# A new issue order at the warp's end, in the attention and in the first layer's output

### What is the reference?

```python
# L0: Gram matrix of shifted rows, used as a 7-tap filter over t2; plus two depthwise convolutions
t2 = conv(x, w2, (0, 1)); t3 = einsum('nakhw,nbhw->nakb', t1, x) / sqrt(h * w)
t8 = conv(x, w8, (4, 4), dilation=(2, 2), groups=c)          # 25 taps
t10 = einsum('nakb,nakhw->nbhw', p9w * p6w * t3, t4) / sqrt(c * 7)
out = t8 - (t10 - t7)
# L1: linear attention, once over qkv ("base"), once over a 5x5 aggregate of it ("agg")
vk = einsum('bhdn,bhen->bhde', v, k)                          # v has a row of ones
out = einsum('bhde,bhen->bhdn', vk, q)
out = out[:, :, :-1] / (out[:, :, -1:] + ATT_EPS)             # numerator / denominator
out = conv2d(out, w_proj) * inv + bias
# L2: offsets = conv3x3(x); x is sampled bilinearly at grid + offsets (the warp)
# L3: cosine similarity of every pixel with 4 pooled centres, argmax, gather and scatter, 1x1 conv
sim = sigmoid(beta + alpha * einsum('bmc,bnc->bmn', cn, xn))
```

### What was edited?

No instruction of the computation is added or dropped; their order changes on all three engines, and the normalizations' scale is split in two parts. `gn3`'s statistics move from the end of `body` to the start of the next `head`, so that on TensorE and ScalarE `heads(p, 0)` and the last turn and vk of `body` stand ahead of them. VectorE takes `l1_kv(v, 1)` and `heads(v, 0)` right after L3's moments, the two variances (`var_of`) back to back, and `heads(v, 1)` before `l3_means`. The first two numerators of `l1_att` come ahead of `l3_dots`, and two `l3_norm` follow each later part where one did. The denominators' uses of the `pa` ring are renumbered for this. In L0 TensorE turns the Gram matrix ahead of `l2_off(v, 0, 0)`; VectorE adds l0_out's first block ahead of `l2_step(v, 0)`, the second and third right after it, and two taps and the statistics come between those and the last block. The taps are spread anew: two fewer stand ahead of `l0_gram`.

```diff
@@ -76,9 +76,9 @@
 PA_L1 = PA_TURNS + 2 * len(BLOCKS)
 PA_BASE = PA_L1 + NCH + KVR
 PA_DEN = PA_BASE + NCH * (4 + TURNS)
-DEN_USE = (PA_DEN - TURNS + 1, PA_DEN + 6)
+DEN_USE = (PA_DEN - TURNS + 1, PA_DEN + 2)
 NB = len(BLOCKS)
-NUM_USE = (PA_DEN + 1, PA_DEN + 3, PA_DEN + 6, PA_DEN + 8)
+NUM_USE = (PA_DEN + 2, PA_DEN + 4, PA_DEN + 6, PA_DEN + 8)
 PA_ATT = PA_DEN + 2 + 2 * NB
 ATT = [("num", 0), ("num", 1), ("proj", 0), ("num", 2), ("proj", 1), ("num", 3), ("proj", 2), ("proj", 3)]
 PA_USES = PA_ATT + 2 * len(ATT)
...
@@ -922,13 +921,14 @@
 
             def head(p, v, u):
 
-                if v is not None:
+                if u is not None:
+                    gn3(u)
+                if p is not None:
+                    gn0(p)
+                if v is not None:
+                    heads(v, 1)
                     att_base(v, 0)
                     att_base(v, 1)
-                if p is not None:
-                    gn0(p)
-                if v is not None:
-                    heads(v, 1)
                 if u is not None:
                     l3_centres(u)
                 if v is not None:
@@ -936,21 +936,21 @@
                     att_base(v, 3)
                 if u is not None:
                     l3_through(u)
+                if v is not None:
+                    l1_att(v, 0, 2)
+                if u is not None:
                     l3_dots(u)
-                    for g in range(6):
+                    l3_norm(u, 0)
+                g = 1
+                for k in range(2, len(ATT)):
+                    if v is not None:
+                        l1_att(v, k, k + 1)
+                    if u is not None:
                         l3_norm(u, g)
-
-                def between(k):
-                    if u is not None and k >= 1:
-                        l3_norm(u, 5 + k)
-
-                if v is not None:
-                    l1_att(v, between)
-                elif u is not None:
-                    for k in range(len(ATT)):
-                        between(k)
-                if u is not None:
-                    for g in range(5 + len(ATT), 2 * NJ + 1):
+                        l3_norm(u, g + 1)
+                    g += 2
+                if u is not None:
+                    for g in range(g, 2 * NJ + 1):
                         l3_norm(u, g)
                 rounds = l0_convs(p) if p is not None else None
                 if p is not None:
@@ -975,11 +975,10 @@
                     l3_out(u, 0, NCH)
                 if p is not None:
                     rounds(8, NG)
+                if p is not None:
+                    l0_turn_gram(p)
                 if v is not None:
                     l2_off(v, 0, 0)
-                if p is not None:
-                    l0_turn_gram(p)
-                if v is not None:
                     l2_off(v, 0, 1)
                 if p is not None:
                     l0_out(p, 0)
...
@@ -1013,8 +1012,6 @@
                             agg_turn(p, c - 1, ends[c - 1])
                     if v is not None and c in OFF_AT:
                         l2_off(v, OFF_AT[c], 1)
-                if v is not None:
-                    gn3(v)
                 if p is not None:
                     heads(p, 0)
                     agg_vk(p, NCH - 2)
...
@@ -1042,20 +1039,26 @@
             act.wait_ge(w_loaded.sem, 16 * NLOADS)
             fn(bn_t[:, 0:1], wt["bn_l"][:, 3:4], ACT.Sqrt, bias=eps[:, 1:2]).then_inc(bn_var_ready.sem, 1)
 
-            def std(g, i):
+            def root(g, i):
                 act.wait_ge(var_ready[g].sem, var_ready[g].at(i))
                 if g == 1:
                     fn(mv[:, g, 6:7], mv[:, g, 5:6], ACT.Sqrt, bias=eps[:, 4:5], scale=1.0 / H_SCALE ** 2)\
                         .then_inc(std_ready[g].sem, 1)
                 else:
                     fn(mv[:, g, 6:7], mv[:, g, 5:6], ACT.Sqrt, bias=eps[:, 0:1]).then_inc(std_ready[g].sem, 1)
+
+            def scaled(g, i):
                 act.wait_ge(scale_ready[g].sem, scale_ready[g].at(i))
+
+            def std(g, i):
+                root(g, i)
+                scaled(g, i)
 
             def norm(out, src, g, lo=0, hi=P):
                 return fn(out, src, ACT.Identity, bias=mv[lo:hi, g, 7:8], scale=mv[lo:hi, g, 2:3])
 
             def gn0(p):
-                std(0, p)
+                scaled(0, p)
                 act.wait_ge(hp_border.sem, hp_border.at(p))
                 norm(hp[:, L0R:L0R + H, L0C:L0C + W], rc(xN, W), 0).then_inc(h_ready[0].sem, 1)
 
@@ -1139,8 +1142,6 @@
 
             def heads(p, t):
                 A.n = DEN_USE[t] - 1
-                if t:
-                    act.wait_ge(pa.free.sem, pa.free.at(p, A.n))
                 act.wait_ge(pa.full.sem, pa.full.at(p, A.n + 1))
                 b = A.bank()
                 fn(den[0:DROWS, t, :], b[0:DROWS, 0:CH], ACT.Identity, bias=eps[0:DROWS, 2:3]).then_inc(pa.free.sem, 1)
...
@@ -1229,10 +1230,16 @@
 
             def head(p, v, u):
 
+                if u is not None:
+                    root(3, u)
+                if p is not None:
+                    root(0, p)
+                if u is not None:
+                    gn3(u)
+                if v is not None:
+                    heads(v, 1)
                 if p is not None:
                     gn0(p)
-                if v is not None:
-                    heads(v, 1)
                 if u is not None:
                     l3_centres(u)
                     l3_norms(u, 0, 2 * NJ)
...
@@ -1408,6 +1413,9 @@
                 dve.wait_ge(ring.ring.free.sem, ring.ring.free.at(i, ring.n))
                 V.scalar_tensor_tensor(mv[:, g, 5:6], mv[:, g, 4:5], mv[:, g, 4:5], mv[:, g, 3:4], ALU.mult, ALU.add)\
                     .then_inc(var_ready[g].sem, 1)
+
+            def inverse_of(g, sg, i):
+
                 dve.wait_ge(std_ready[g].sem, std_ready[g].at(i))
 
                 V.tensor_copy(mv[:, g, 3:4], mv[:, g, 2:3]).then_inc(sg.sem, 1)
@@ -1416,6 +1424,10 @@
                 dve.wait_ge(sg.sem, sg.at(i, tick(sg)))
                 V.tensor_scalar(mv[:, g, 7:8], mv[:, g, 3:4], mv[:, g, 2:3], -1.0, ALU.mult, ALU.mult)\
                     .then_inc(scale_ready[g].sem, 1)
+
+            def scale_of(ring, g, sg, i):
+                var_of(ring, g, i)
+                inverse_of(g, sg, i)
 
             def gn0_stats(p):
...
@@ -1877,71 +1891,77 @@
                 if u is not None:
                     gn3(u)
                 if v is not None:
+                    l1_kv(v, 1)
                     heads(v, 0)
                 if u is not None:
+                    var_of(VD, 3, u)
+                if p is not None:
+                    gn0(p)
+                if u is not None:
+                    inverse_of(3, dve_v, u)
+                if p is not None:
+                    inverse_of(0, dve_p, p)
+                if v is not None:
+                    heads(v, 1)
+                if u is not None:
                     l3_means(u)
-                if v is not None:
-                    l1_kv(v, 1)
-                if p is not None:
-                    gn0(p)
                 if v is not None:
                     att_base(v, 0)
                     att_base(v, 1)
                 if u is not None:
                     l3_centres(u)
-                if p is not None:
-                    l0_t8(p, 0, 1)
-                if v is not None:
-                    heads(v, 1)
+                if v is not None:
                     att_base(v, 2)
                     att_base(v, 3)
                 if u is not None:
                     l3_centre_norms(u)
                     l3_centres_scaled(u)
                 if p is not None:
+                    l0_t8(p, 0, 1)
+                if u is not None:
+                    l3_through(u)
+                if p is not None:
                     l0_t8(p, 1, 2)
-                if u is not None:
-                    l3_through(u)
-                if p is not None:
-                    l0_t8(p, 2, 3)
+                if v is not None:
+                    l1_att(v, 0, 2)
                 if u is not None:
                     l3_dots(u)
                 if v is not None:
-                    l1_att(v)
-                if p is not None:
-                    l0_t8(p, 3, 5)
+                    l1_att(v, 2, len(ATT))
+                if p is not None:
+                    l0_t8(p, 2, 5)
                 if u is not None:
                     l3_norms(u)
                 if p is not None:
-                    l0_t8(p, 5, 7)
+                    l0_t8(p, 5, 6)
                 if u is not None:
                     l3_cosines(u)
                 if p is not None:
-                    l0_t8(p, 7, 9)
+                    l0_t8(p, 6, 8)
                 if u is not None:
                     l3_select(u)
                 if p is not None:
-                    l0_t8(p, 9, 13)
+                    l0_t8(p, 8, 11)
                 if u is not None:
                     l3_masked(u)
                 if p is not None:
```

(143 more changed lines are left out.)

### What did one profiled run look like?

How to read it: one execution, slowest core, us unless ns; L and a number is a source line. 1 busy time by engine, 2 the same in 40 slices (tenths; PEclk the granted TensorE clock), 3 DMA queues, 4 the chain that set the end, 5 groups by cost and what they waited for, 6 DMA issues and landing times.

```text
span 4191.5 us, 97819 instructions
## 1 busy us (share of the span) xinstructions
PE 3220.0 (77%) x41448; PEld 2068.8 (49%) x41448; DVE 3108.6 (74%) x5290; ACT 1539.5 (37%) x2289; POOL 109.4 (3%) x285
## 2 busy tenths in 40 slices
PE   3699579977896779977797779967798779975107
PEld 1366236644464536644464545644465545653106
DVE  6600869968797769958797778958798687955992
ACT  1032146423552236413452236413453235514321
POOL 0000000000000000000000000000000000000000
PEclk9899689978898889978898789978899689987555
DMA  1000000110001000010001000010001000010000
GB/s 42 16 2 19 19 1 3 33 35 16 2 18 52 1 16 3 18 51 16 2 18 35 18 17 2 18 51 16 1 14 39 18 16 2 3 51 16 0 16 16
DMA packets 27071, 76.93 MB, mean 18 GB/s; under 512 B 5600, under 2 KB 23392, under 8 KB 23392
## 3 DMA queue, kind: packets, MB, share of 16 engines
q1 hardware_dynamic: 26592, 70.26, 5.3%
HBM read 41.34 MB, written 16.06 MB: 14 GB/s over the span
## 4 chain that ended last, share of the span: by engine, by line
DVE 45%; PE 30%; issue 16%; ACT 4%; DVEq 2%; DMA 2%; SPq 1%; POOL 0%; ACTq 0%; POOLq 0%
DVE arena_v L1636 13%; DVE xP L1442 10%; DVE arena_v L1628 8%; PE bank L545 7%; PE bank L726 3%; PE bank L809 3%; PE bank L667 2%; PE bank L835 2%; PE bank L819 2%; PE bank L637 2%; PE bank L766 2%; PE bank L906 2%; PE bank L684 1%; DVE h L1442 1%; DVE gmax L1596 1%
## 5 line engine op out<-in xcount | busy, mean ns | idle before, releaser
L1628 DVE TENSOR_TENSOR arena_v<-arena_v,hr_f 128x392 f32<-128x392 f32 x1600 | 863.1, 559 | 70.7 <-ACT arena_v L1185 43.6
L667 PE MATMUL bank<-S,w_qk 64*128 64x448 f16 x8400 | 816.1, 351 | 0.4 <-ACT qa L1130 0.4
L1636 DVE TENSOR_TENSOR arena_v<-arena_v 128x392 f32<-128x392 f32 x1280 | 714.6, 558 | 3.9
L667 PEld LDWEIGHTS bank<-S,w_qk 64*128 64x128 f16 x8400 | 402.3, 93 | 399.5 <-issue 5.7
L1442 DVE SCALAR_TENSOR_TENSOR xP<-S,w_w_l,xP 128x3136 f32<-128x3136 f32 x128 | 445.8, 3483 | 8.3 <-DVE arena_v L1847 0.9
L766 PE MATMUL bank<-h,w_off 64*128 64x385 f16 (+3 forms) x3456 | 315.9, 340 | 144.9 <-ACT off L1169 126.6
L684 PE MATMUL bank<-S,w_v 64*64 64x224 f16 x16800 | 420.9, 257 | 0.9 <-issue 0.9
L684 PEld LDWEIGHTS bank<-S,w_v 64*64 64x64 f16 x16800 | 406.4, 106 | 22.1 <-issue 21.5
L1181 ACT ACTIVATE arena_v<-off,hatk 128x392 f32<-128x392 f32 x640 | 335.0, 610 | 96.5 <-DVEq L1711 94.6
L766 PEld LDWEIGHTS bank<-h,w_off 64*128 64x128 f16 x3456 | 177.5, 98 | 277.5 <-issue 151.3
L1169 ACT ACTIVATE off<-bank,w_div 64x392 f32<-64x392 f32 x256 | 149.0, 582 | 347.1 <-PE bank L766 343.6
(11 more groups left out here) (209 smaller groups left out, 4181.8 us busy)
## 6 DMA issues: line engine op xcount, KB each, us to landing
arena_v<-heads SPq DMA_DIRECT2D x112, 224.0 KB, 4.0
h<-in_x SPq DMA_DIRECT2D x8, 1568.0 KB, 6.6
off<-xV SPq DMA_DIRECT2D x8, 1568.0 KB, 7.2
out<-off SPq DMA_DIRECT2D x8, 1568.0 KB, 5.2
heads<-qa SPq DMA_DIRECT2D x16, 196.0 KB, 2.2
hr_f<-in_off_l SPq DMA_DIRECT2D x1, 1152.0 KB, 5.5
p<-in_p_l SPq DMA_DIRECT2D x2, 112.0 KB, 2.8
w_w_l<-in_w_l SPq DMA_DIRECT2D x1, 192.0 KB, 2.4
```

The costliest lines, as they stand in the source:

```text
L667: last = mm(two[im], w_qk[ps, wl, t, :], st[ps, hl, RC * c + dy:RC * c + dy + RC, dx:dx + W], start=(t == 0 and n == 0), stop=(t == K5 * K ...
L1628: op((ky, kx, "m"), V.tensor_tensor(rc(out, W), rc(wx[:, kx, :], W), hr[:, r0 + ky:r0 + ky + SUBR, kx:kx + W], ALU.mult))
L1636: op((ky, kx), V.tensor_tensor(row, row, wtmps[:, kx % 2], ALU.add))
```

### What were the times without the change?

| what | value |
|---|---|
| time, median of three | 4197.12 us |
| the profiled execution | 4193.39 us, span 4191.5 us, granted clock 0.862 |
| TensorE matmul busy (PE) | 3220.0 us (77%) |
| VectorE busy (DVE) | 3108.6 us (74%) |
| ScalarE busy (ACT) | 1539.5 us (37%) |
| the chain that ended last, by engine | DVE 45%; PE 30%; issue 16%; ACT 4% |
| the same instruction in two steady steps starts at | 1912.39 us and 2390.37 us |

### What was expected?

VectorE was taken to set the time wherever the change acts, so its idle time would go: 26 us a step, 156 us over six full steps, plus about 30 us, from 4197 us to 4011 us; predicted 4010 us, range 3955 to 4080.

### Faster or slower?

Change in run time: -3.3%.

The changed kernel takes 4058.09 us (median; 4055.11 to 4060.99) against 4193.26 us for the kernel before (4186.31 to 4202.34) measured beside it: ratio 0.9673, 95% interval 0.966 to 0.9686, or 135 us less.

A forecast was written before the change was run, and what follows sets the result against it.

The forecast's parts named there:

- L0 13 us a step: In l0, VectorE waits of 6.78, 11.36 and 3.00 us, 21.1 us, go against about 8 us new: net gain 13 us.
- the new wait ahead of the warp step: In l0, VectorE has fewer taps while the first block is made and should wait there about 8 us.
- VectorE's 6.78 us wait for the turned Gram matrix: In l0, this idle time was counted within the 21.1 us of VectorE waits expected to go.
- the warp's end, 11 us a step: At the warp's end, 14.7 us of VectorE waits go and about 4 us come: net gain about 11 us.
- the new path through the aggregate denominators: At the warp's end, VectorE waits for them through TensorE and, behind L3's normalization, ScalarE: estimated 4 us.
- The attention's 2 us a step: In the attention, numerators moved ahead of the dots fill a little of an 11.51 us wait: gain about 2 us.
- The steps at the ends: The first, second and last two steps have parts of the gain, about 30 us.
- the way to a slower kernel: Waits of 20 us (l0_out's first block) and 10 us (aggregate denominators), late norms delaying L0: about 4230 us; slower 0.03.

### Why was the prediction right on the direction and its gain too large by over a third?

The measured 4058 us lies in the range of 3955 to 4080 us, and the forecast of a faster kernel held: 4010 us was predicted, 187 us less than before, and 135 us came.

**The main cause was in L0, and it was seen.** With L0's part alone on the kernel before, the time fell from 4200.9 to 4097.9 us. Two thirds of that are the addition of the first block ahead of the warp's first step: put back behind it, all else kept, the changed kernel took 4126.8 us instead of 4058.1, which is half of the whole gain. What the other third comes from was not isolated. With the addition late TensorE waits 13.47 us for the two PSUM banks that only this addition frees, and VectorE 12.39 us for the third block; with the addition early, TensorE makes blocks three and four while VectorE warps. The prediction gave L0 13 us a step; the stage gained 11.3. It priced the new wait ahead of the warp step at 8 us and the trace has 4.14 + 5.53 = 9.7 us.

**One term of that sum was no gain.** VectorE's 6.78 us wait for the turned Gram matrix was counted as idle time that goes with the earlier turn. Turned late again, the matrix made the wait return in full and the kernel took 4060.1 us instead of 4058.1: the two waits behind it fell from 9.7 to 2.7 us. TensorE, for which VectorE waits, has one chain up to the first block, and the turn is 0.5 us of it. That the sum for L0 came out nearly right is in part luck: a gain that is none stood against a new wait of 8 us, and with the turn late only 2.7 us of that wait were left.

**The step that failed is the warp's end, 11 us a step predicted, 5.3 measured.** The three old waits of VectorE there, for the base denominators, their transfer and L3's centres, 14.7 us in all, went as foreseen. What was mis-sized is the new path through the aggregate denominators, put at 4 us: it cost 2.92 + 6.38 = 9.3 us, and 2.39 us followed in att_base. The 5.3 us that were gained are these 3.0 and some 2 us of smaller waits that the prediction did not list. The prediction overlooked that the statistics moved to the top of `head`, which is the top of the loop: TensorE comes to them only after its jump back, and stands idle 6.37 us there, 5.8 of them with its input ready, then forms the denominators in 7.65 us where the step entered from above takes 5.50. With TensorE's loop written out and nothing else changed, the kernel took 4027.6 us and this stage 35.0 us instead of 40.9: 5.9 us more of gain, 11.2 in all.

The Trainium skill, page "Advanced Engine Details and Errata", section "Control Flow Timing", puts a compare-and-branch at about 108 ns. The trace holds no record of TensorE's branch, and the 6.37 us idle here are some sixty times that figure, so the branch alone does not explain them; the measurement decides.

**The attention's 2 us a step were 0.2, and the reason given is only part of it.** The prediction said that the moved numerators gain little because the same norms then stand between the later parts. With the old warp's end that is what the runs show: 4094.4 against 4097.9 us. TensorE sets the time there and not VectorE, which the prediction took for the limit everywhere: it was busy for 42.10 of the stage's 44.17 us before and for 42.50 of 44.01 after. With the new warp's end the attention's old order costs 64 us (4121.8 against 4058.1). In the old order the norms fall into a stretch in which the granted clock of TensorE is 0.50, that is 1.2 GHz, until 39 us after the end of `l3_through`; in the new order it is back at 1.00 (2.4 GHz) after 22 us, and in the kernel before it was after 16. So behind the new warp's end TensorE stays longer at half clock, and the new attention order wins most of that back: the stage as a whole is 0.2 us shorter. The old attention order had such a long stay in one step even with the old warp's end (34 us and 52.5 us for the stage, in the kernel before); the new order had none in any run. The clock was not in the prediction at all. The Trainium skill, page "TensorE: Matmul & The Clock Gate", section "What's actually happening", says that "the default state is throttled, and activity releases the throttle"; the two levels in these windows agree with it, but TensorE was busy for 36.90 of those 39 us and stayed at half clock, so the busy share of a profile does not tell when the clock comes back. What released it earlier in the new order was not isolated; in its trace 3.27 us of the numerators' matmuls stand directly ahead of the dots, where the old order begins with the dots.

**The steps at the ends** were put at 30 us and gave about 15, of which some 13 came before the first full step. The six full steps gave 119 us of the predicted 156.

Of the way to a slower kernel that was named (a 20 us wait for L0's first block, a 10 us wait for the aggregate denominators, and late norms holding up L0's convolutions) the second came nearly whole, with 9.3 us; the first was 9.7 us with the wait for the offsets, and the late norms cost 1.1 us a step with the old warp's end.

### What carries over to other kernels?

Free the banks of a long chain before the consumer goes off for a long piece of other work: one 1.9 us addition moved ahead of a 29 us warp step was worth half of the gain here. Waits in a row behind one engine's chain don't add up: find the last point that the chain sets, and count only what moves that. Before moving work across a loop's edge, look at how long each engine stands idle at its jump. And where TensorE sets the time, compare its granted clock before and after any change of order: a gain or a loss there can be the clock's.

### What did the runs show of the hardware?

At the jump back of its loop TensorE stood idle for 6.37 us in the changed kernel, 5.8 of them with its input ready. There was no such idle time when the same step was entered from above or the loop was written out, and writing it out brought 31 us. In the kernel before, 3.41 us stand idle at the same jump, at a place where VectorE had other work. Why the two differ is open.

TensorE was busy for 36.90 of 39 us with small f32 matmuls and was granted half its clock throughout. Two orders of the same work, with about the same busy share, left that state 17 us apart in each steady step, and the two kernels took 4121.8 and 4058.1 us. A reordering that goes with a longer stay at half clock (24 us slower alone) and one that shortens it (4 us faster alone, within the scatter) brought 40 us together, which neither shows when timed alone. What brings the clock back is open.
